# Graph network on one core: pipelining the stages between the message loops by chunks of four buckets, and alternating the array halves in the receivers' gathers

### Which function is being tuned?

```python
h = h @ W_in + b_in                                   # 6250 x 128
def layer(hc, p):
    m = jnp.concatenate([hc[row], hc[col]], axis=1)   # row = src, col = dst
    m = silu(m @ w1 + b1)                             # E x 64
    m = silu(m @ w2 + b2)
    agg = segment_sum(m, row, num_segments=N)
    z = silu(jnp.concatenate([hc, agg], axis=1) @ m1 + c1)
    return hc + z @ m2 + c2
...                                                   # 4 layers
x = layernorm(x + h @ W_out + b_out)
```

### Which lines change?

The layers are unrolled, and the weights of all four are loaded during the preparation. The table is kept in DRAM already split (src_parts, dst_parts: three bf16 parts), so windows, senders' rows and spilled rows are loaded ready for use; the windows go half by SyncE's queue, half by ScalarE's, and the senders' rows by a DMA of ScalarE's queue instead of a copy. Between two loops one software pipeline goes over chunks of four buckets: transposes, update, and the next layer's table, one chunk behind the other; after the last layer the output product and the normalization take the table's place. The leftover edges of a layer now run ahead of its loop. In the loop, each pair of receivers' gathers of the two halves is interleaved matmul by matmul, and pick_t is laid out in pairs of tiles, so its weight columns are two elements apart and not eight.

```diff
+        def chunk(k):
+
+            n0, w = CHUNKS[k]
+            return n0 // NT, w // NT
+
+        def through(k):
+
+            return sum(chunk(k))
+
+        def wait_tables_out(eng, l):
+
+            for s in range(SLOTS):
+                uses = sum(k % SLOTS == s for k in range(NCH))
+                eng.wait_ge(table_out[s], 2 * DMA * uses * (l + 1))
+
+        def load_windows(eng, engines, w):
+
+            eng.sem_inc(turn, 1)
+            _, first = nc.values_load_multi_w_load_instructions(
+                nq_i[0:1, w * QW:(w + 1) * QW], engines=engines, min_val=0, max_val=N - P,
+                skip_runtime_bounds_check_because="a receiver is 0 to N - 1, and the smaller of it and N - P is stored")
+            for k in range(QW):
+                eng.dma_start(tab_b[:, w * QW + k, :, :].rearrange("p k e -> p (k e)"),
+                              dst_parts[bass.ds(first[k], P), :]).then_inc(win_in[w], DMA)
...
-                for g in range(NG):
-                    sp.wait_ge(tab_sum, l * NG + g + 1)
-                    for k, d in enumerate((src_table, dst_table)):
-                        sp.dma_start(d[g * GT * NT:(g + 1) * GT * NT, :].rearrange("(i p) e -> p i e", p=NT),
-                                     tab_f[0:NT, g % 2, :, k * EH:(k + 1) * EH]).then_inc(table_out[g % 2], DMA)
-                for s in range(2):
-                    sp.wait_ge(table_out[s], DMA * NG * (l + 1))
-                sp.sem_inc(turn, 1)
-                for w in range(NW):
-                    _, first = nc.values_load_multi_w_load_instructions(
-                        nq_i[0:1, w * QW:(w + 1) * QW], engines=SP_ONLY, min_val=0, max_val=N - P,
-                        skip_runtime_bounds_check_because="a receiver is 0 to N - 1, and the smaller of it and N - P is stored")
-                    if w >= 2:
-                        sp.wait_ge(win_r, l * NW + w - 1)
-                        sp.sem_inc(turn, 1)
-                    for k in range(QW):
-                        sp.dma_start(win_f[:, w % 2, k, :], dst_table[bass.ds(first[k], P), :]).then_inc(win_in[w % 2], DMA)
+                for k in range(NCH):
+                    (b0, nb), s = chunk(k), k % SLOTS
+                    sp.wait_ge(tab_lo, l * NCH + k + 1)
+                    for c, d in enumerate((src_parts, dst_parts)):
+                        sp.dma_start(d[b0 * NT:(b0 + nb) * NT, :].rearrange("(i p) e -> p i e", p=NT),
+                                     tab_s[0:NT, s, :, :, :].rearrange("p (i c) k e -> p i c (k e)", c=2)[:, 0:nb, c, :]
+                                     ).then_inc(table_out[s], DMA)
+                wait_tables_out(sp, l)
+                for w in range(0, NW, 2):
+                    load_windows(sp, SP_ONLY, w)
+                with sp.Fori(0, n_trips) as j:
+
+                    sp.wait_ge(g_read, done(l * n_trips + j + 1))
+                    wait_gathered(sp, odd, pair * (n_trips + 1) + j + 1)
+                    sp.dma_start(g_idx[:, :], records[bass.ds((j + 1) * P, P), :]).then_inc(g_idx_in, DMA)
...
+                for k in range(NCH):
+                    n = 2 * chunk(k)[1]
+                    pool.wait_ge(tab_mid, l * NCH + k + 1)
+                    G.tensor_tensor(tab_s[0:NT, k % SLOTS, 0:n, 2, :], tab_r1[0:NT, k % 2, 0:n, :],
+                                    tab_s[0:NT, k % SLOTS, 0:n, 1, :], ALU.subtract).then_inc(tab_lo, 1)
+                if l:
+                    pool.wait_ge(agg_set, l * NCH)
+                G.memset(agg_g, 0.0).then_inc(g_zero, 1)
...
+            def table_sum(l, k):
+
+                n, s = l * NCH + k, k % 2
+                nb = chunk(k)[1]
+                v.wait_ge(tab_ps, n + 1)
+                if k >= 2:
+                    v.wait_ge(tab_r, n - 1)
+                V.tensor_tensor(tab_f[0:NT, s, 0:2 * nb, :].rearrange("p (i c) e -> p i (c e)", c=2),
+                                psum[0:NT, 2 + k % 2, 0:nb * P].rearrange("p (i c) -> p i c", c=P),
+                                bc(b1_bc[0:NT, l, :], [NT, nb, P], 1), ALU.add).then_inc(tab_sum, 1)
+
+            def table_rest(l, k):
+
+                n, s, m = l * NCH + k, k % 2, 2 * chunk(k)[1]
+                v.wait_ge(tab_hi, n + 1)
+                if k >= 2:
+                    v.wait_ge(tab_lo, n - 1)
+                V.tensor_tensor(tab_r1[0:NT, s, 0:m, :], tab_f[0:NT, s, 0:m, :], tab_s[0:NT, k % SLOTS, 0:m, 0, :],
+                                ALU.subtract).then_inc(tab_r, 1)
+
+            for k in range(NCH + 1):
+                if k < NCH:
+                    table_sum(0, k)
+                if k:
+                    table_rest(0, k - 1)
+
+            for l in range(L):
...
-                        V.tensor_tensor(pick_t[:, s, :, 0:tiles], lane1_t[:, :, 0:tiles],
-                                        bc(recv[:, bass.ds(2 * i3 + b, 1), u:u + tiles].rearrange("p o t -> p (o t)"),
-                                           [P, P, tiles], 1), ALU.is_equal).then_inc(pick_t_ready[s], 1)
+                        V.tensor_tensor(pick_t[:, s, 0:tiles // 2, :, :], bc(lane1_t[:, :, :], [P, tiles // 2, P, 2], 1),
+                                        bc(recv[:, bass.ds(2 * i3 + b, 1), u:u + tiles].rearrange("p o (k w) -> p (o k) w", w=2),
+                                           [P, tiles // 2, P, 2], 2), ALU.is_equal).then_inc(pick_t_ready[s], 1)
...
+                def agg_whole(k):
+
+                    b0, nb = chunk(k)
+                    V.tensor_tensor(agg[0:NT, b0:b0 + nb, :], agg[0:NT, b0:b0 + nb, :], agg_g[0:NT, b0:b0 + nb, :],
+                                    ALU.add).then_inc(agg_set, 1)
+
+                agg_whole(0)
+                for j in range(NCH + 4):
+                    if j + 1 < NCH:
+                        agg_whole(j + 1)
+                    if j < NCH:
+                        w = CHUNKS[j][1]
+                        v.wait_ge(agg_tr, done(l * NCH + j + 1))
+                        if j >= 3:
+                            v.wait_ge(u_ps_ready, l * NCH + j - 2)
+                        V.tensor_copy(aggT[:, j % 3, 0:w].rearrange("p (i c) -> p i c", c=NT),
+                                      psum[0:EH, j % 2, :].rearrange("p (i c) -> p i c", c=P)[:, 0:w // NT, 0:NT]
+                                      ).then_inc(aggT_ready, 1)
+                    if 0 <= j - 2 < NCH:
+                        k = j - 2
+                        n0, w = CHUNKS[k]
+                        v.wait_ge(upd_ps, l * NCH + k + 1)
+                        V.scalar_tensor_tensor(hT[:, n0:n0 + w], psum[:, 6 + k % 2, 0:w], c2_sb[:, l:l + 1], hT[:, n0:n0 + w],
+                                               ALU.add, ALU.add).then_inc(h_ready, w // NT)
+                    if 0 <= j - 3 < NCH and l + 1 < L:
+                        table_sum(l + 1, j - 3)
+                    if 0 <= j - 4 < NCH and l + 1 < L:
+                        table_rest(l + 1, j - 4)
+                    if 0 <= j - 3 < NCH and l + 1 == L:
+                        k = j - 3
+                        b0, nb = chunk(k)
+                        at = slice(b0, b0 + nb)
+                        Y, SQ, ST = y[0:NT, at, :], msg[0:NT, k % 2, 0:nb, :], stat[0:NT, :, at]
+                        v.wait_ge(o_ps, k + 1)
+                        if k == 0:
+                            v.wait_ge(x_fin_set, 1)
+                        V.tensor_tensor(Y, psum[0:NT, 2 + k % 2, 0:nb * F].rearrange("p (i f) -> p i f", f=F),
+                                        x_fin[0:NT, at, :], ALU.add).then_inc(o_step, 1)
+                        v.wait_ge(o_step, k + 1)
+                        step(V.reduce_sum(ST[:, 0, :], Y, AX.X))
+                        step(V.tensor_scalar(ST[:, 0, :], ST[:, 0, :], 1.0 / F, None, ALU.mult))
+                        step(V.tensor_tensor(Y, Y, bc(ST[:, 0, :], [NT, nb, F], 2), ALU.subtract))
+                        step(V.tensor_tensor(SQ, Y, Y, ALU.mult))
+                        step(V.reduce_sum(ST[:, 1, :], SQ, AX.X))
+
+            ST = stat[0:NT, :, :]
...
+            def table_hi(l, k):
+
+                n, s, m = l * NCH + k, k % SLOTS, 2 * chunk(k)[1]
+                act.wait_ge(tab_sum, n + 1)
+                uses = sum(c % SLOTS == s for c in range(NCH)) * l + k // SLOTS
+                if uses:
+                    act.wait_ge(table_out[s], 2 * DMA * uses)
+                A.copy(tab_s[0:NT, s, 0:m, 0, :], tab_f[0:NT, k % 2, 0:m, :]).then_inc(tab_hi, 1)
+
+            def table_mid(l, k):
+
+                n, s, m = l * NCH + k, k % SLOTS, 2 * chunk(k)[1]
+                act.wait_ge(tab_r, n + 1)
+                A.copy(tab_s[0:NT, s, 0:m, 1, :], tab_r1[0:NT, k % 2, 0:m, :]).then_inc(tab_mid, 1)
+
+            for k in range(NCH + 1):
+                if k < NCH:
+                    table_hi(0, k)
+                if k:
+                    table_mid(0, k - 1)
+            for l in range(L):
+                wait_tables_out(act, l)
+                act.sem_inc(turn, 1)
 
```

(177 more changed lines are left out.)

346 lines of the change are left out of this document (117 added, 229 removed).

### What did one profiled run look like?

The page is one execution under the profiler, slowest core; times in us unless marked ns, Lnnn a source line. Parts: engine busy times, 40 slices in busy tenths (PEclk is TensorE's granted clock), DMA queues, the critical chain, the costliest instruction groups (busy, mean ns, idle before and its releaser), DMA issues.

```text
span 4530.7 us, 152680 instructions
## 1 busy us (share of the span) xinstructions
PE 3802.3 (84%) x61334; PEld 3175.3 (70%) x61934; DVE 3592.7 (79%) x6196; ACT 1883.5 (42%) x3570; POOL 383.1 (8%) x518
## 2 busy tenths in 40 slices
PE   4666614999999939999999669999998399999994
PEld 3344413888888628888887358888885388888872
DVE  3899964999999629999998369999995399999973
ACT  1000003555555325555554145555552255555530
POOL 1000001000000020000000010000000200000000
PEclk8677756999999969999999789999999699999996
DMA  2000013554555224455554144554551345555531
GB/s 59 1 1 1 1 33 96 154 153 152 153 153 151 78 64 149 153 153 153 152 152 122 43 117 152 152 153 153 151 153 47 89 153 151 152 153 153 153 89 29
DMA packets 408932, 512.61 MB, mean 113 GB/s; under 512 B 141932, under 2 KB 199309, under 8 KB 408717
## 3 DMA queue, kind: packets, MB, share of 16 engines
q1 hardware_dynamic: 396917, 501.52, 37.1%
q0 software_dynamic: 7040, 7.10, 1.2%
q10 hardware_dynamic: 4860, 2.48, 0.2%
HBM read 493.12 MB, written 17.82 MB: 113 GB/s over the span
## 4 chain that ended last, share of the span: by engine, by line
PE 73%; issue 12%; DVE 10%; POOL 2%; DMA 2%; ACTq 1%; ACT 0%; POOLq 0%; DVEq 0%; SPq 0%
PE psum L1052 73%; DVE osd L666 2%; DVE a_i L661 2%; DVE picks L678 2%; DVE oh L634 1%; ACTq L933 1%; POOL tab_a L514 1%; POOL tab_b L519 1%; DMA aggT<-in_x_dram 0%; DMA gath<-dst_table,g_idx 0%; DMA spill_g<-dst_table,spill_at 0%; DMA records<-rec,pos_i 0%; DVE recv L712 0%; POOL gath L498 0%; DVE idx L676 0%
## 5 line engine op out<-in xcount | busy, mean ns | idle before, releaser
L1017 ACT ACTIVATE msg<-psum 128x512 f32<-128x512 f32 (+1 forms) x1000 | 554.4, 554 | 1077.4 <-PE psum L1052 1077.4
L1052 PE MATMUL psum<-w_sb,s 128*128 128x128 f32 x7208 | 968.8, 275 | 32.9 <-ACT s L1034 1.1
L1052 PEld LDWEIGHTS psum<-w_sb,s 128*128 128x128 f32 x7208 | 948.3, 192 | 22.3 <-ACT s L1034 1.6
L1052 PE MATMUL psum<-pick,rows 125*64 125x512 bf16 (+1 forms) x6000 | 778.6, 367 | 217.6 <-ACT rows L998 217.6
L1052 PEld LDWEIGHTS psum<-pick,tab_b 128*64 128x64 bf16 x36000 | 840.5, 113 | 164.7 <-issue 1.0
L1052 PE MATMUL psum<-pick,tab_b 128*64 128x80 bf16 (+5 forms) x36000 | 859.1, 199 | 0.0
L1052 PE MATMUL psum<-msg,pick_t 128*128 128x192 bf16 x7200 | 817.4, 254 | 12.0 <-DVE msg L855 12.0
L850 DVE TENSOR_TENSOR msg_r<-msg 128x512 f32<-128x512 f32 (+1 forms) x1000 | 635.3, 635 | 209.8 <-ACT msg L1021 202.5
L825 DVE TENSOR_SCALAR pick<-ids_bc,part 128x2048 bf16<-128x2048 bf16 (+1 forms) x1000 | 699.8, 700 | 47.0 <-DMA ids_bc<-dst_rows_d 42.6
L1007 ACT ACTIVATE s<-psum 128x512 f32<-128x512 f32 (+1 forms) x1000 | 557.7, 558 | 323.5 <-PE psum L1052 323.0
L1052 PEld LDWEIGHTS psum<-msg,pick_t 128*128 128x128 bf16 x7200 | 637.9, 147 | 51.2 <-issue 13.3
(11 more groups left out here) (227 smaller groups left out, 2452.8 us busy)
## 6 DMA issues: line engine op xcount, KB each, us to landing
ids_bc<-src_rows_d SPq DMA_DIRECT2D x800, 256.0 KB, 3.1
ids_bc<-dst_rows_d SPq DMA_DIRECT2D x800, 256.0 KB, 3.6
ids_bc<-src_rows_d SPq DMA_DIRECT2D x200, 128.0 KB, 2.7
ids_bc<-dst_rows_d SPq DMA_DIRECT2D x200, 128.0 KB, 3.0
msg<-dst_table SPq DMA_DIRECT2D x216, 32.0 KB, 1.7
src_table<-pick SPq DMA_DIRECT2D x40, 156.2 KB
dst_table<-pick SPq DMA_DIRECT2D x40, 156.2 KB
spill_g<-dst_table,spill_at POOLq DMA_INDIRECT x200, 3.1
```

The source lines that it names most:

```text
L1017: A.activation(msg[:, s, 0:tiles, :].rearrange("p t e -> p (t e)"), z_ps[:, s, 0:tiles * EH], ACT.Silu).then_inc(msg_set, 1)
L1052: return nc.tensor.matmul(o, a, b, start=start, stop=stop)
```

### What were the times without the change?

| | |
|---|---|
| time, median of 3 runs | 4528.36 us (4527.72 to 4533.59) |
| the profiled execution | 4532.55 us, span 4530.7 us |
| busy: PE, DVE, ACT, POOL | 84%, 79%, 42%, 8% |
| preparation, until the first weights of layer 0 are fetched (650.15) | 650 us |
| head: from there to the first msg_r of layer 0 (753.34) | 103 us |
| a gap: last bucket sum of layer 0 to first msg_r of layer 1 | 162 us |
| loop steady state, one bucket | about 15.7 us |
| tail: last bucket sum (4385.13) to the end | 145 us |

### Did it help?

The kernel now needs 3.8% less time.

The changed kernel takes 4355.0 us (median of 4 runs, 4352.22 to 4357.52), 0.9615 of the time before (95% interval 0.9599 to 0.9632): 173 us less. Its profiled execution has a span of 4350.4 us, 180.3 less than before.

| stretch | before, us | after, us | difference |
|---|---|---|---|
| preparation, until lane_t is cast | 647.4 | 644.9 | -2.5 |
| head, to the first bucket sum | 123.9 | 128.3 | +4.4 |
| four loops | 766.4, 767.0, 766.9, 766.5 | 757.0, 757.0, 757.0, 765.1 | -30.6 |
| three gaps | 179.8, 185.1, 182.2 | 143.4, 144.7, 160.8 | -98.2 |
| tail | 145.6 | 92.2 | -53.4 |

What follows compares the result with a forecast made beforehand. TensorE was taken to bound the loops, serial stages with no full engine the gaps. From 4528 us, 300 for gaps, head and tail and 80 in the loops came off: about 4150 us, 8 in 10 between 4050 and 4260.

Steps and rivals of the forecast that it cites:

- The pipeline, 65 us with filling: Between loops: 13 chunks of transposes, update and table in one pipeline, about 4.5 us of TensorE each, 65 us with filling.
- The head, whose table no longer waits for its stores, saves about 45: Before the first loop, 103 us long: the table would stop waiting for its stores, saving about 45 us.
- Its loads run beside the leftover edges: Between loops: split-form window loads run beside the leftover edges, which stay at about 20 us with their gather.
- A gap was forecast at 97 us: Between two loops, last bucket sum to next msg_r: from 162 to about 97 us, 65 saved three times, 195.
- The tail, 60 us: After the last loop, 145 us long: normalization joins the pipeline, saving about 60 us.
- Alternating halves should overlap better: Receivers' gathers in the loop: 0.1 us saved per unit, 1000 units, less what VectorE cannot follow, 80 us.
- The rival: In the loop: pick_t's comparison slows from 0.68 to about 1.2 us per unit, kernel about 4690 us; slower given 0.03.

### Why was the prediction wrong in its size?

The direction was right, the size was not: 4150 us was forecast, a gain of 378, and 4355.0 was measured, a gain of 173. The main cause of the gain is the pipeline between the loops: with the next layer's table put back behind the whole update the kernel took 4446.7 us, 92 more, and each gap was 30 to 31 us longer. The main cause of the shortfall is that the forecast priced the table's stores, and the issue of the window loads, at nothing. With the stores cut by partitions the kernel took 4293.5 us, 58 us less by stages; with ScalarE's window loads moved 4301.3 us, 45 less by stages. The two were not tried together. The second cause is the 80 us for alternating the array halves, which brought nothing.

- **The pipeline, 65 us with filling: right within 5 us.** The last update step lies 65 us after the last bucket sum (1530.20 to 1594.85) and the last table step 70. A chunk takes 4.97 us in the steady part, where I had put about 4.5, and TensorE is busy in all of it (49.0 of the 49 us from 1545 to 1594).
- **"The head, whose table no longer waits for its stores, saves about 45": wrong.** The head got 4.4 us longer, and the table still waits for its stores. They run at 90 GB/s in both kernels, and in split form the table has 4.8 MB instead of 3.2, about 53 us. With each store cut into 112 and 13 partitions, the bytes the same, the head fell by 27.5 us and each gap by 9 to 11. The mean busy share of the 16 DMA engines was 0.39 in that stage, and 0.72 with the stores cut. The Trainium skill, "DMA: Bandwidth & Descriptors", section "Why a DMA increments its semaphore by 16 and not by 1", says that a copy is spread over the largest number of engines up to 16 that divides its slowest dimension; for 125 partitions that is 5 of 16, or 0.31, and for 112 all 16. The rates come close to that rule: the load of x, which is over 125 partitions too, moved at 91 GB/s uncut and at 280 while its 112 partitions moved, a ratio of about 0.33. The shares agree in direction only; what they would be by the rule no run shows. The forecast also left out that the head takes over the leftover edges of layer 0, 34 us there, in place of the window loads that stood there before and were issued for 37.7 us.
- **"Its loads run beside the leftover edges": wrong, and priced at nothing.** ScalarE has to issue 24 of the 54 window loads, 16.6 us, before it comes to the edges' silu, whose input had been ready for 13.5 us. With these loads moved behind the silus the gaps fell by 8 to 14 us and the head by 10.5. A gap was forecast at 97 us to the first msg_r; the first one measured 125: 70 for the pipeline and its last table step, 14 until the last store had landed (nothing forecast), 33 for the leftover edges (20 forecast), 13.5 of them ScalarE's issuing, and 7 to fill the loop.
- **The tail, 60 us "where normalization joins the pipeline": near in number, by luck.** It gave 53 us, but 17 of them are the leftover edges, which moved to the head, and 19.4 the wait for x, which moved to the last layer's start. About 17 are left for the pipeline and b_out.
- **The load of x, the kernel's input, for the residual was not in the sum at all.** At the last layer's start it stands ahead of the ids in SyncE's queue, and held them for 16.5 us. Cut in two, it left the third gap 10.7 us shorter. The addition of b_out, before on VectorE in the tail and now on GpSimd in the last loop, cost that loop 8 us.
- **"Alternating halves should overlap better", 80 us: wrong in its cause.** The 42 gathers of a unit take 0.84 us in either order; with the old order put back the kernel took 4356.5 us, no difference. I had read the 0.84 us as a lack of overlap, and the row doesn't say that. The loops still gained 31 us, from the layout of pick_t: its weight columns lie two elements apart instead of eight, the load takes 98 ns instead of 147, and eight sums 0.67 us instead of 0.72. With the old layout put back the kernel took 4402.6 us, 48 more.
- **The rival, that VectorE's comparison loses its rate in the new layout, did not happen:** 631 ns on average before and after, as the same pair layout in the preparation had shown.

By stages, the head (45 forecast, 4 lost) and the gaps (195 forecast, 98 measured) make 146 of the 205 us missed; the loops make 49, the tail 7.

### What carries over to other kernels?

When a stage is taken off the engines and given to DMA, price it by bytes over the rate that the trace shows for such transfers, and look at the busy share of the DMA engines beside it: a low share under a steady rate says that the transfer is badly spread, not that the memory is full. In an engine with a program of its own, count the time to issue DMAs as work in that engine's order, and put what others wait for ahead of it. And before an order of matmuls is changed for overlap, ask of the trace whether the time is lost there at all.

### What did the runs show of the hardware?

A GpSimd instruction stopped VectorE outright. In the last loop of the kernel after (VectorE's, then GpSimd's timeline) one pick, 0.75 us otherwise, takes 7.73 us, as long as GpSimd adds b_out; without that addition the loop took 757.6 us instead of 765.1:

```profile
4200.10 7.73 DVE L862 TENSOR_SCALAR pick<-ids_bc,part 128x2048 bf16<-128x2048 bf16 x1
```

```profile
4200.32 6.95 POOL L551 TENSOR_TENSOR big<-big,b_out_bc 125x3200 f32<-125x3200 f32 x1
```

A queue that is behind shows as a longer issue of whatever comes next: the ids that took 16.46 us to issue were 256 KB, which elsewhere issue in 0.33 us; it was the 1.6 MB of x ahead of them.
